# Weighing the expert outputs in feature rows, and turning only their sum to token rows, in two mixture-of-experts stages

## The diff under test

The expert weights of a tile (128 images by 5 tokens by 8 experts) are transposed by TensorE in one step, copied by ScalarE to `share_T`, stored to a small tensor in DRAM, and read back by eight DMAs of which each repeats one expert's row over 64 partitions. So the weights lie in feature rows. VectorE then reads the down products straight from `psY`, adds the bias (layer 0), multiplies by the weights and writes `y`: 4 instructions of 640 columns for a tile. GpSimd adds the four pairs to `y_sum` (in the last tile VectorE does), TensorE turns that sum alone, 5 transposes for a tile, ScalarE copies it to `y_out`, and GpSimd adds its two sides to the residual. All four down products of a tile now run in the next tile, and those of the last tile after its units; the ring of `hid` buffers has five pairs' places, not two. The marks that place routing and normalisation on VectorE are moved. The loops are written out for each tile.

```diff
         gate_bank = [u % 3 if u < first_of[2] + 2 else (u - 1) % 3 for u in range(UPG)]
-    NHID = max(hid_of) + 1
+    RING = PAIRS + 1
+
+    def hid_of(g, u):
+
+        p, half, chunk = units[u]
+        place = (g * PAIRS + p) % RING
+        if layer == 0:
+            return place * 8 + u - first_of[p]
+        return place * 4 + 2 * half + chunk % 2 if chunk < E else RING * 4 + g % 2 * 6 + 2 * (chunk - E) + half
+
+    NHID = RING * (8 if layer == 0 else 4) + 12 * layer
...
-        y = [sb(f"y{k}", [128, PAIRS, TOK]) for k in range(2)]
-        scaled = sb("scaled", [B, T, E * D])
-        sum4, sum2, sum1 = sb("sum4", [B, T, 4 * D]), sb("sum2", [B, T, 2 * D]), sb("sum1", [B, T, D])
+        share_T = sb("share_T", [T * E, B])
+        share = sb("share", [128, PAIRS, TOK])
+        y, y_sum, y_out = sb("y", [128, PAIRS, TOK]), sb("y_sum", [128, TOK]), sb("y_out", [B, T, 2 * D])
...
+        def outputs_ps(p, last):
+
+            if last and p % 2:
+                return [psU[half][:, 0:HALF] for half in range(2)]
+            return [psY[:, half, :] for half in range(2)]
+
+        def turned_ps(t, last):
+
+            if layer == 1 and last and t == T - 1:
+                return psU[2][:, 0:2 * D]
+            t0 = max(t0 for t0, _ in TURNS if t0 <= t)
+            return psM[:, (t - t0) * 2 * D:(t - t0 + 1) * 2 * D]
...
-            need(eng, down_mm, g * PAIRS + (units[u][0] - 1))
+            need(eng, down_mm, (g - 1) * PAIRS + units[u][0])
 
         if layer == 0:
             LOGITS, DOWN = (0, 2), 4
-            OUTS = [(0, 7), (1, 2), (1, 7), (2, 2), (2, 6)]
-            TURN = [(3, 2)]
-            WEIGH = [(0, 7), (1, 3), (1, 7), (2, 3), (2, 7)]
-            HI, KEEP, EXP = (1, 5), [(3, 2)], (3, 0)
+            OUTS, READS = [(1, 0)], [(1, 1)]
+            SHARES, SHARES_READ = (2, 6), (2, 7)
+            TURN, KEEP = [(3, 2)], [(3, 2)]
+            HI, EXP = (1, 5), (2, 1)
             NORM_STEPS, ASK_STEPS, END_STEPS = 5, TOP_TWO_LINKS + 1, 5
             LAST_SLOTS = {(0, 7): "ss", (1, 1): "sssss", (1, 7): "sssss", (2, 1): "mmm", (2, 7): "mmm", (3, 3): "s"}
-            SLOTS = {(0, 4): "aannnnnn", (1, 4): "naaaaaa", (2, 4): "naaaaaaa", (3, 4): "eeeeee"}
+            SLOTS = {(0, 4): "aaaannnn", (1, 1): "nn", (1, 4): "aaaaaaan", (2, 0): "aaa", (2, 4): "neeeeee"}
         else:
             LOGITS, DOWN = (0, 0), 1
-            OUTS = [(0, 3), (1, 0), (1, 3), (2, 0), (2, 2)]
-            TURN = [(3, 1), (3, 3)]
-            WEIGH = OUTS
-            HI, KEEP, EXP = (1, 3), [(3, 1), (3, 3)], (0, 3)
+            OUTS, READS = [(1, 0), (1, 3)], [(1, 1), (1, 4)]
+            SHARES, SHARES_READ = (2, 3), (3, 0)
+            TURN, KEEP = [(3, 1), (3, 3)], [(3, 1), (3, 3)]
+            HI, EXP = (1, 3), (0, 3)
             NORM_STEPS, ASK_STEPS, END_STEPS = 2, 2, 18
-            SLOTS = {(0, 1): "aaaannn", (1, 1): "neeeeee", (2, 1): "neeeeee", (3, 1): "eeeeeee"}
+            SLOTS = {(0, 1): "aaaannn", (0, 4): "ee", (1, 1): "neeeeeee", (1, 4): "eee", (2, 1): "neeeeeee"}
...
-                def add_tokens(g, tokens):
-                    for t in range(tokens):
-                        pool.wait_ge(scaled_set, g * T + (t + 1))
-                        chain.link(pool.tensor_tensor(sum4[:, t, :], scaled[:, t, 0:4 * D], scaled[:, t, 4 * D:8 * D], ALU.add))
-                        pool.sem_inc(summed, 1)
-                        chain.link(pool.tensor_tensor(sum2[:, t, :], sum4[:, t, 0:2 * D], sum4[:, t, 2 * D:4 * D], ALU.add))
-                        chain.link(pool.tensor_tensor(sum1[:, t, :], sum2[:, t, 0:D], sum2[:, t, D:2 * D], ALU.add))
-
-                def add_first(g):
-
-                    tile = resid[:, bass.ds(g * T, T), :]
-                    chain.link(pool.tensor_tensor(tile, tile, src[:, bass.ds(g * T, T), :], ALU.add))
-
-                def add_up(g):
-                    add_tokens(g, T)
+                def add_pairs(j):
+
+                    need(pool, out_mm, j * PARTS)
+                    pool.wait_ge(weighed, j * PAIRS + 2)
+                    pool.tensor_tensor(y_sum[:, :], y[:, 0, :], y[:, 1, :], ALU.add).then_inc(summed, 1)
+                    for p in (2, 3):
+                        pool.wait_ge(summed, j * SUMS + (p - 1))
+                        pool.wait_ge(weighed, j * PAIRS + (p + 1))
+                        pool.tensor_tensor(y_sum[:, :], y_sum[:, :], y[:, p, :], ALU.add).then_inc(summed, 1)
+
+                def add_first(j):
+
+                    tile = resid[:, j * T:(j + 1) * T, :]
+                    chain.link(pool.tensor_tensor(tile, tile, src[:, j * T:(j + 1) * T, :], ALU.add))
+
+                def add_up(j):
                     if layer == 1:
-                        add_first(g)
-                    tile = resid[:, bass.ds(g * T, T), :]
-                    pool.tensor_tensor(tile, tile, sum1[:, :, :], ALU.add).then_inc(added, 1)
-                    pool.wait_ge(added, g + 1)
+                        add_first(j)
+                    tile = resid[:, j * T:(j + 1) * T, :]
+                    pool.wait_ge(out_read, (j + 1) * PARTS)
...
+                    chain.link(pool.tensor_tensor(tile, tile, y_out[:, :, 0:D], ALU.add))
+                    pool.tensor_tensor(tile, tile, y_out[:, :, D:], ALU.add).then_inc(added, 1)
+                    pool.wait_ge(added, j + 1)
 
                 if ahead:
                     pool.memset(ahead.into[0:D, 2 * W:], 0.0).then_inc(zeros, 1)
...
+                for g in range(NT):
+                    if g < NT - 1 or ahead:
+                        deviation(g + 1)
+                    if g == NT - 1 and ahead:
+                        deviation(NT + 1)
+                    if g >= 2:
+                        add_up(g - 2)
+                    if g >= 1:
+                        add_pairs(g - 1)
...
+                def store(j):
+                    sp.wait_ge(added, j + 1)
+                    sp.dma_start(out[:, j * T:(j + 1) * T, :], resid[:, j * T:(j + 1) * T, :]).then_inc(stored, 16)
+
+                for g in range(NT):
+                    if layer == 1 and g >= 2:
+                        store(g - 2)
+                    for p in range(PAIRS):
+                        need(sp, share_in[p], 32 * (g - 1))
+                    sp.wait_ge(shares_set, g + 1)
+                    sp.dma_start(shares[g % 2].rearrange("t e b -> (t e) b"), share_T[:, :]).then_inc(shares_kept, 16)
+                    sp.wait_ge(shares_kept, 16 * (g + 1))
+                    for p in range(PAIRS):
+                        need(sp, weighed, (g - 1) * PAIRS + (p + 1) if g else 0)
+                        for side in range(2):
+                            sp.dma_start(share[64 * side:64 * side + 64, p, :].rearrange("d (t b) -> d t b", b=B),
+                                         shares[g % 2][:, 2 * p + side, :].unsqueeze(0).to_broadcast([64, T, B])).then_inc(share_in[p], 16)
                 if layer == 1:
-                    with sp.Fori(0, NT) as g:
-                        sp.wait_ge(added, g + 1)
-                        sp.dma_start(out[:, bass.ds(g * T, T), :], resid[:, bass.ds(g * T, T), :]).then_inc(stored, 16)
+                    store(NT - 2)
+                    store(NT - 1)
...
-                def read_y(g, slot, p):
-                    act.wait_ge(down_mm, g * PAIRS + (p + 1))
-                    if p == 0:
-                        need(act, out_mm, (g - 1) * T)
-                    dst = y[slot][:, p, :].rearrange("d (x n) -> d x n", x=2)
-                    if layer == 0:
-                        ins = act.activation(dst, psY, ACT.Identity, bias=late[:, c["b2"]][:, p:p + 1])
-                    else:
-                        ins = act.copy(dst, psY)
-                    ins.then_inc(y_out, 1)
+                def read_out(j, part, last=False):
+                    t0, t1 = TURNS[part]
+                    act.wait_ge(out_mm, j * PARTS + (part + 1))
+                    need(act, added, j)
+                    act.copy(y_out[:, t0:t1, :].rearrange("b t n -> b (t n)"),
+                             psM[:, 0:(t1 - t0) * 2 * D]).then_inc(out_read, 1)
+
+                def read_shares(g):
+                    act.wait_ge(shares_mm, g + 1)
+                    need(act, shares_kept, 16 * g)
+                    act.copy(share_T[:, :], psM[0:T * E, SHARES_AT:SHARES_AT + B]).then_inc(shares_set, 1)
...
+                        for part in range(PARTS):
+                            if g >= 2 and (p, k) == READS[part]:
+                                read_out(g - 2, part)
+                        if (p, k) == SHARES_READ:
+                            read_shares(g)
+                        for part in range(PARTS):
+                            if front and (p, k) == KEEP[part]:
+                                keep_transposed(g + 1, part)
...
+                over_bodies(body)
+                body(NT - 1)
+                for part in range(PARTS):
+                    read_out(NT - 2, part)
...
```

(218 more changed lines are left out.)

78 lines of the change are left out of this document (23 added, 55 removed).

## What the kernel has to compute

```python
# expert layer 0 (hidden width 256)
topk_scores, topk_idx = jax.lax.top_k(gate_scores, K)
topk_probs = jax.nn.softmax(topk_scores, axis=-1)
combine = jnp.sum(topk_probs[..., None] * jax.nn.one_hot(topk_idx, E), axis=-2)
for e in range(E):
    h = jax.nn.relu(jnp.einsum('bsd,hd->bsh', x, W1[e]) + b1[e])
    y = jnp.einsum('bsh,dh->bsd', h, W2[e]) + b2[e]
    out = out + combine[..., e:e + 1] * y
...
# expert layer 1 (hidden width 170)
for e in range(NE):
    hh = jax.nn.silu(flat @ w1[e].T) * (flat @ w3[e].T)
    out = out + weights[:, e:e + 1] * (hh @ w2[e].T)
return x + out.reshape(Bx, Tx, Cx)
```

## Baseline

| what | value |
|---|---|
| measured time, median of 3 runs | 1119.44 us (1119.05 to 1119.71) |
| span of the profiled execution | 1120.4 us |
| TensorE matmul busy | 1041.2 us (93%) |
| VectorE busy | 856.0 us (76%) |
| ScalarE busy | 610.7 us (55%) |
| GpSimd busy | 446.2 us (40%) |
| mean granted TensorE clock | 0.978 |
| first and last transpose of `y` (both layers) | 252.7 and 1110.3 us |

### One profiled run, no edit

How to read it: one execution, slowest core, us unless ns; L and a number is a source line. 1 busy time by engine, 2 the same in 40 slices (tenths; PEclk the granted TensorE clock), 3 DMA queues, 4 the chain that set the end, 5 groups by cost and what they waited for, 6 DMA issues and landing times. The chain is left out here.

```text
span 1120.4 us, 24166 instructions
## 1 busy us (share of the span) xinstructions
PE 1041.2 (93%) x8747; PEld 764.9 (68%) x8747; DVE 856.0 (76%) x2048; ACT 610.7 (55%) x1321; POOL 446.2 (40%) x595
## 2 busy tenths in 40 slices
PE   6897889699999999999888799988999999999996
PEld 2475756477777777776665477755777777777774
DVE  2786959867777777778877589956788888888876
ACT  2375645565665555566337567755554554455452
POOL 3224402304443444434357577800244333344433
PEclk9898999989999999999989999999999999999999
DMA  8200000000000000000001000000000000000000
GB/s 230 126 1 2 2 1 2 1 1 1 1 1 1 1 1 2 1 1 1 1 24 42 8 2 2 3 2 1 1 7 7 13 8 7 7 8 7 7 7 12
DMA packets 5236, 15.56 MB, mean 14 GB/s; under 512 B 608, under 2 KB 3936, under 8 KB 4736
## 3 DMA queue, kind: packets, MB, share of 16 engines
q1 hardware_dynamic: 4784, 9.97, 3.1%
q0 software_dynamic: 336, 4.07, 0.9%
HBM read 11.91 MB, written 2.13 MB: 13 GB/s over the span
## 5 line engine op out<-in xcount | busy, mean ns | idle before, releaser
L1522 PE MATMUL moe_psU<-moe_nT_parts,moe_w_hi 128*128 128x320 f32 x988 | 324.5, 339 | 4.5 <-DVE moe_hid L1425 2.3
L1522 PE MATMUL moe_psU<-moe_nT_parts,moe_w_lo 128*128 128x320 f32 x988 | 296.5, 310 | 0.0
L1522 PEld LDWEIGHTS moe_psU<-moe_nT_parts,moe_w_hi 128*128 128x128 f32 x988 | 187.5, 190 | 60.6 <-issue 50.3
L1522 PEld LDWEIGHTS moe_psU<-moe_nT_parts,moe_w_lo 128*128 128x128 f32 x988 | 188.4, 191 | 0.0
L1419 DVE TENSOR_TENSOR moe_hid<-moe_psU,moe_silu 128x320 f32<-128x320 f32 x286 | 139.1, 491 | 49.8 <-ACT moe_silu L1193 40.7
L1093 POOL TENSOR_TENSOR moe_sum<-moe_scaled 128x256 f32<-128x256 f32 x124 | 93.5, 754 | 161.7 <-DVE moe_scaled L1409 161.4
L1193 ACT ACTIVATE moe_silu<-moe_psU 128x320 f32<-128x320 f32 x286 | 125.4, 439 | 56.1 <-PE moe_psU L1522 39.2
L1198 ACT ACTIVATE moe_hid<-moe_psU,middle 128x320 f32<-128x320 f32 x260 | 129.4, 527 | 30.9 <-PE moe_psU L1522 28.9
L1425 DVE TENSOR_SCALAR moe_hid<-moe_psU,middle 128x320 f32<-128x320 f32 x156 | 85.5, 549 | 55.8 <-PE moe_psU L1522 54.9
L1533 PE MATMUL moe_psY<-moe_hid,late 128*64 128x320 f32 x832 | 123.4, 439 | 0.9 <-DVE moe_hid L1419 0.9
L1533 PE MATMUL moe_psY<-moe_hid,middle 128*64 128x320 f32 x832 | 123.4, 439 | 0.7 <-ACT moe_hid L1198 0.7
(11 more groups left out here) (356 smaller groups left out, 1932.2 us busy)
## 6 DMA issues: line engine op xcount, KB each, us to landing
images<-in_x SPq DMA_DIRECT2D x8, 576.0 KB, 11.1
late<-in_late POOLq DMA_DIRECT2D x1, 2263.5 KB, 11.3
out_tokens<-h SPq DMA_DIRECT2D x13, 160.0 KB, 1.8
middle<-in_middle POOLq DMA_DIRECT2D x1, 1554.0 KB, 6.9
project_turns<-in_turns SPq DMA_DIRECT2D x8, 160.0 KB, 2.2
early<-in_early SPq DMA_DIRECT2D x1, 1043.0 KB, 19.0
turns_first<-in_turns SPq DMA_DIRECT2D x4, 160.0 KB, 2.5
turns_first<-in_turns POOLq DMA_DIRECT2D x1, 160.0 KB, 11.5
```

The costliest lines, as they stand in the source:

```text
L1522: last = pe.matmul(psum[:, 0:HALF], w[:, col:col + SPLIT], moving, start=(part == 0), stop=(part == 1))
```

## On the chip

About level: a run takes 0.46% less time than it did.

| | kernel before | changed kernel |
|---|---|---|
| median time | 1120.71 us (20 runs) | 1116.3 us (20 runs) |
| ratio to before | | 0.9954, 95% interval 0.9934 to 0.9974 |
| span of the profiled execution | 1120.4 us | 1117.0 us |
| timed beside that profile | not recorded | 1118.76 us |

What follows compares the result with a forecast made beforehand. It took TensorE's instruction stream to bound the kernel: 1119.4 us before, less 36 saved, plus 3 for stalls and 1 more, gives 1087 us, between 1076 and 1108.

Steps and rivals of the forecast that it cites:

- TensorE's stream bounds the steady tiles, and 1.4 us leave it for each: Steady tiles of both expert layers: time follows always-busy TensorE's stream; 1.4 us saved a tile, 36 us for 26 tiles.
- The prices of the transposes: TensorE's stream: about 0.43 us per group of four, 0.54 us for the sum's five, about 0.2 us for the weights' one.
- VectorE gives up 3.4 us and gets the same; 3 us in all for stalls: VectorE, each tile: five 683 ns multiplications become four of about 0.85 us; stalls 3 us in all, in layer 1.
- The down products moved to the end cost 1 to 3 us a layer, about given back by a shorter tail: Layer ends: three down products moved from each first tile lose 1 to 3 us a layer, shorter tail about returning it.
- The weights come too late through DRAM: Rival, weights' DRAM trip: late or reads too long; 2 us wait per tile makes 1139 us; slower overall 0.09.

## Afterwards

### Why the prediction was wrong

**The main cause.** In the steady tiles the change takes 1.0 to 1.5 us out of TensorE's stream, and GpSimd's two residual adds, at the place that the change gives them, take most of it back. Each of them (320 columns, 0.87 us) starts just as VectorE has a row of 40-column routing operations. A VectorE operation that reads SBUF twice and starts behind such an add does not finish while it runs: in layer 0, 0.20 us became 0.61 and 0.92 us, ending 0.05 us after GpSimd's. Behind them in VectorE's queue stand the multiplication of the down products and an eviction, and TensorE stopped for 1.15 us in each tile of layer 0. In layer 1 the held operations (0.78 and 0.89 us) are steps towards the expert weights, and TensorE, which has to transpose these weights since the change, stopped for 0.40 us ahead of that transpose; its stream is 0.55 us late from there, and a few products further by the 0.80 us that such a tile loses. With the residual adds cut from 320 columns to 16 (the rest of the residual sum is left out), the tiles of layer 0 fell from 22.99 to 21.9 us, those of layer 1 from 25.51 to 24.71, and the kernel took 1095.07 us, 2.2% less than before (ratio 0.9784, 0.9768 to 0.98), where the changed kernel gains 0.5%. That their place in the tile is what makes the adds harmful is read from the traces; no run moved them with their length kept.

The Trainium skill, page "SBUF — State Buffer", section "SBUF: two separate sides", tells of one port pair that VectorE and GpSimd share: a VectorE operation with two SBUF inputs (against a GpSimd one that reads SBUF) or in a 2-port mode, or the GpSimd operation, whichever starts first, has the pair for its whole instruction. This trace agrees for the adds: the held operations end 0.05 us after GpSimd's, and a reduction with one input just ahead of them, beside the same add, kept its 0.20 us. It doesn't agree for every GpSimd instruction: beside a power of 5 columns that read SBUF too and lasted 1.17 us, VectorE's two-input operations kept 0.19 to 0.20 us. There the measurement decides: not each GpSimd instruction holds VectorE for its whole length.

**"TensorE's stream bounds the steady tiles, and 1.4 us leave it for each": half right.** The prices of the transposes were about right (0.54 us for the five of the sum, and 0.11 for that of the weights, where 0.2 was put). Without the residual adds' interference the tiles are 1.05 us shorter in layer 0 and 1.48 us in layer 1 than before, on average 1.3, against 1.4 forecast; two short stops of about 0.24 us each are left in a tile of layer 0. But the forecast took a TensorE that is busy all the time as one that stays so. In the changed kernel it did not: ten tiles of layer 0 gained nothing (22.95 to 22.99 us) and ten of layer 1 gained 0.68 us each.

**"VectorE gives up 3.4 us and gets the same; 3 us in all for stalls": the step that failed.** The sum was right: four multiplications of 0.88 us (layer 0) or 0.82 us (layer 1) against five of 0.68. But the stalls, put at 3 us and expected in layer 1, were 1.08 us for a tile of layer 0 and 0.80 us for one of layer 1 (the tile less that with the residual adds cut), some 19 us in 20 tiles. The forecast looked at GpSimd's busy share, which even fell from 43 to 32 us in 100, and not at how long its single instructions are and beside what they run. The kernel before has the same meeting: there the same routing operation of layer 0 takes 0.50 us, held by an add of 256 columns (0.83 us), and the operation that writes layer 1's expert weights 0.71 us, held by a residual add. But there ScalarE read the down products, no product of TensorE read the expert weights, and TensorE was busy in all of the stretch. So the change did not bring the holding up; it made TensorE wait for what stands behind it in VectorE's queue, and the forecast gave that 3 us in all.

**"The down products moved to the end cost 1 to 3 us a layer, about given back by a shorter tail": wrong.** The first two tiles of each layer did get shorter, by 10.3 us in all, though 14.2 us of down products (six of 2.37) and two groups of 20 transposes (2.15 each) left them. But the end of layer 0 grew by 9.8 us and that of layer 1 by 2.7. Of the 9.8 us, 4.9 came from ScalarE's order: it had to copy the turned sum of the last tile but one, which stands behind a down product, before it made the parts that VectorE waits for ahead of its multiplications. With the parts made first, 4.9 us came back (4.0 against the lowest of four other runs with the old order). Another 2.4 us are the four unread products, which ran beside VectorE's last reduction in the kernel before and now run alone; without them the recurrence began so much earlier, though no gain of the whole kernel was measured. The rest, 2.5 us, was not taken apart, nor were layer 1's 2.7.

**"The weights come too late through DRAM": did not happen.** With the reads of the weights cut to a fifth of their bytes the tiles stayed at 22.98 and 25.51 us and the kernel at 1116.46 us. It was named as the strongest way to a slower kernel; the one that acted, an engine off the path that holds up one on it, was not named.

### To carry to other kernels

When an engine with time to spare gets new work, ask what runs on its neighbours in that very moment, not only how busy it is: here 1.7 us of GpSimd additions in a tile, on an engine that is idle for two thirds of the time, cost 0.8 to 1.1 us of TensorE. Ask too what TensorE now reads of the held engine's queue: in the kernel before the same holding up cost nothing. In a profile the mark is a small VectorE operation of a known length (0.20 us) that lasts to 0.05 us behind the end of a GpSimd add. And look at every queue by which a delay reaches TensorE: with the late eviction of VectorE given to ScalarE, whose queue waited for VectorE too and got longer by it, the layer 0 tile still took 23.02 us.

### What the runs showed of the hardware

- A VectorE tensor_tensor of 40 columns with both inputs in SBUF, and in layer 1 a tensor_scalar of 40 columns with one, lasted 0.61 to 1.19 us when it started behind a GpSimd add of 320 or 640 columns (0.87 or 1.55 us), and 0.18 to 0.20 us without. Beside a GpSimd power of 5 columns (1.17 us) the tensor_tensor kept its 0.20 us. VectorE operations with one input in PSUM were not held: evictions of 320 columns kept 0.53 to 0.55 us.
- Repeated reads from DRAM beside the matmuls, 34 MB in all (a DMA share of 0.29 in layer 0 and 0.20 in layer 1), cut to 9 MB changed no steady tile's length by more than 0.02 us.
- After TensorE had waited 2.96 us at the end of layer 0, its granted clock was 0.83 of full between 530 and 540 us (a mean over 1.2 and 2.4 GHz), and a group of down products took 3.71 us in place of 2.37.
